# Mixture-of-experts rows added in memory block by block, first loads moved, ranks by two products

### What does this kernel compute?

```python
x = x + latent_attention(layernorm(x))     # 32 heads, low-rank queries, keys and values, rotary, causal
x = x + ffn(layernorm(x))

def ffn(x):
    x = x + grouped_attention(rms(x) * ln_w)             # 32 query heads, 8 key heads of 64, rotary, causal
    h = rms(x) * ff_ln_w
    topv, topi = top_k(h @ wg, 4)                        # 16 experts, 4 for each token
    weights = zeros.at[topi].set(softmax(topv))
    a = silu(einsum('bsd,edh->bseh', h, w1)) * einsum('bsd,edh->bseh', h, w3)
    y = einsum('bseh,ehd->bsed', a, w2)
    return x + einsum('bsed,bse->bsd', y, weights)
```

### What does the change do?

Six things change together. (1) The tiles and first loads of an attention belong to an object made ahead of the input stage, which issues the loads ahead of its last batch's stores; to make room, some tiles of the second input stage share memory, and its raw weights come in two halves. (2) Ranks come from two products over four tiles at once, with running counts kept by VectorE; the positions for the final gather are no longer worked out. (3) A sorted row has 265 numbers in place of 256: the row, its token, its four experts and four weights. The fills of the sorted area change with it, and two sums in memory are filled with zeros too. (4) In the experts stage VectorE reads the tags of each block (token, weight), the weight enters the product of the two halves, and GpSimd adds the block's output rows to their tokens' rows in one of two sums in memory, by an indirect transfer that adds. (5) TensorE loads both registers at the head of a step. (6) At the end both sums are loaded in four groups and added to the residual.

```diff
+ROW = D + 1 + 2 * TOPK
...
+            with sp.Fori(0, B - 1) as b:
+                store(b, sp.snap(b * NT))
+            sp.wait_ge(stored, 16 * N_STORES * B)
+            following.load_first(sp, hbm["rope_latent"], scratch["q_src"][0], [scratch["k"][0]], [scratch["v"][0]])
+            store(B - 1, (B - 1) * NT)
...
+class AttentionInputs:
+
+
+    def __init__(self, nc, ctx, sems, name, q_slots, k_slots, copies):
+        def sb(tile, shape, dt=F32):
+            return ctx.enter_context(nc.sbuf_tensor(f"{name}_{tile}", shape, dt))
+
+        self.q_src = sb("q_src", [P, q_slots, S], F32R)
+        self.keys = [sb(f"keys{c}", [P, k_slots, S], F32R) for c in range(copies)]
+        self.values = [sb(f"values{c}", [P, NT, HD]) for c in range(copies)]
+        self.rope = sb("rope", [P, 2, NT, DR])
+        self.rope_loaded, self.q_src_loaded = sems("rope_loaded"), sems("q_src_loaded")
+        self.k_loaded = [sems(f"k_loaded{c}") for c in range(copies)]
+        self.v_loaded = [sems(f"v_loaded{c}") for c in range(copies)]
+
+    def load_first(self, sp, rope, q_src, k, v):
+        for n in range(2):
+            sp.dma_start(self.rope[:, n], rope[n].rearrange("(j p) n -> p j n", p=P)).then_inc(self.rope_loaded, 16)
+        sp.dma_start(self.q_src[:].bitcast(F32), q_src).then_inc(self.q_src_loaded, 16)
+        for c, (kk, vv) in enumerate(zip(k, v)):
+            sp.dma_start(self.keys[c][:].bitcast(F32), kk).then_inc(self.k_loaded[c], 16)
+            sp.dma_start(self.values[c][:], vv).then_inc(self.v_loaded[c], 16)
+
+
...
-            sp.dma_start(q_src[:].bitcast(F32), a.scratch["q_src"][0]).then_inc(q_src_loaded, 16)
-            for k in range(2):
-                sp.dma_start(rope[:, k], a.rope[k].rearrange("(j p) n -> p j n", p=P)).then_inc(rope_loaded, 16)
...
-            for c in range(KV):
-                load_keys(c, 0, 0)
-                load_values(c, 0, 0)
...
+            for b in range(B - 1):
+                store(b, b * NT)
+                if b < 2:
+                    sp.wait_ge(w_lo_done, b + 1)
+                    sp.dma_start(raw[:, b].rearrange("p (m n) -> p m n", n=D), wo[b]).then_inc(raw_loaded, 16)
+            sp.wait_ge(q_stored, 32 * B)
+            sp.wait_ge(v_stored, 16 * B)
+            sp.wait_ge(k_stored, 32 * B)
+            following.load_first(sp, hbm["rope_ffn"], scratch["q_src"][0], [scratch["k"][0, c] for c in range(2)],
+                                 [scratch["v"][0, c] for c in range(2)])
+            store(B - 1, (B - 1) * NT)
...
-                for u in range(U):
-                    out = ps_r[g % 2][:, E * u:E * u + E]
-                    nc.tensor.matmul(out, upper[:], member[:, u, :], start=True, stop=(u == 0 and g == 0))
-                    for v in range(u):
-                        nc.tensor.matmul(out, ones[:], member[:, v, :], start=False, stop=(g == 0 and v == u - 1))
-                    if g:
-                        if u == 0:
-                            pe.wait_ge(counted, g)
-                        nc.tensor.matmul(out, ones[:], before[:, g - 1, :], start=False, stop=True)
-                nc.tensor.matmul(ps_r[g % 2][:, 448:448 + E], ones[:], member[:, 0, :], start=True, stop=True).then_inc(ranked, 1)
+                nc.tensor.matmul(ps_r[g % 2][:, 0:U * E], upper[:], member[:].rearrange("p u e -> p (u e)"), start=True, stop=False)
+                pe.wait_ge(counted, g + 1)
+                nc.tensor.matmul(ps_r[g % 2][:, 0:U * E], ones[:], before[:, U * g:U * g + U, :].rearrange("p u e -> p (u e)"),
+                                 start=False, stop=True).then_inc(ranked, 1)
 
...
-                then(nc.vector.tensor_reduce(group_sum[:], member[:].rearrange("p u e -> p e u"), AX_X, ALU.add))
+                for u in range(U):
+                    t = U * g + u
+                    last = nc.vector.tensor_tensor(before[:, t + 1, :], before[:, t, :], member[:, u, :], ALU.add)
+                    if u < U - 1:
+                        then(last)
+                last.then_inc(counted, 1)
+                dve.wait_ge(counted, g + 1)
...
-            def gather_rows(g):
-                mine = slice(U * TOPK * g, U * TOPK * (g + 1))
-                then(nc.vector.tensor_tensor(hot[:], along(chosen[:].rearrange("p t k -> p (t k)")[:, mine]),
-                                             across(numbers[:], U * TOPK), ALU.is_equal))
-                then(nc.vector.tensor_tensor(picked[:], hot[:], across(skipped[:], U * TOPK), ALU.mult))
-                then(nc.vector.tensor_reduce(gather_f[:], picked[:], AX_X, ALU.add))
-                then(nc.vector.scalar_tensor_tensor(out=gather_f[:], in0=gather_f[:], scalar=float(P),
-                                                    in1=rank[:].rearrange("p t k -> p (t k)")[:, mine], op0=ALU.mult, op1=ALU.add))
-                then(nc.vector.tensor_copy(gather_row[:, mine], gather_f[:]))
-
...
                         if not first or c:
                             sp.wait_ge(x_turned, base + c)
+                            sp.wait_ge(tagged, base + c)
                         load(c + 3, named(sp, 1, 3, 0, c, N_BLOCKS) if first else named(sp, 1, 7, j, c, N_BLOCKS))
-                    if not first or c == 3:
-                        sp.wait_ge(y_done, base + (c - 2))
-                        if c == 3:
-                            store(i, 0)
-                        else:
-                            store(j, c + 1)
                     if first and c:
...
             trips(sp, body)
-            for c in range(1, BODY_E):
-                sp.wait_ge(y_done, BLOCKS - 3 + c)
-                store(TRIPS - 1, c)
+            for c in range(BODY_E):
+                sp.wait_ge(y_stored[c], 16 * TRIPS)
+            sp.wait_ge(x1_added, B)
             for g in range(B):
-                sp.wait_ge(combined, NT * TOPK * (g + 1))
-                sp.dma_start(out[g].rearrange("(j p) d -> p j d", p=P), x_res[:, NT * g:NT * g + NT, :]).then_inc(stored, 16)
+                for n, t in enumerate((x1, sum_rows)):
+                    if g:
+                        sp.wait_ge(combined, 2 * (g - 1) + n + 1)
+                    sp.dma_start(t[:].rearrange("p (t d) -> p t d", d=D), sums[n][0:CAP].rearrange("(g t p) d -> g p t d", g=B, p=P)[g])\
+                        .then_inc(sum_loaded[n], 16)
+                if g:
+                    sp.dma_start(out[g - 1].rearrange("(j p) d -> p j d", p=P), x_res[:, NT * g - NT:NT * g, :]).then_inc(stored, 16)
+            sp.wait_ge(combined, 2 * B)
+            sp.dma_start(out[B - 1].rearrange("(j p) d -> p j d", p=P), x_res[:, NT * (B - 1):, :]).then_inc(stored, 16)
             sp.wait_ge(stored, 16 * B)
 
         @block.gpsimd
...
+            def add_rows(c, base, earlier):
+
+
+                wait_alone(pool, y_done, base + (c + 1), passed)
+                if earlier is not None:
+                    wait_alone(pool, y_stored[(c + 2) % BODY_E], earlier, passed)
+                nc.gpsimd.indirect_dma_start(out=sums[c % 2], out_offset=bass.IndirectOffsetOnAxis(ap=token[:, c:c + 1], axis=0),
+                                             in_=y[c][:], in_offset=None, compute_op=ALU.add).then_inc(y_stored[c], 16)
+
+            def add_x1(g):
                 pool.wait_ge(x1_loaded, 16 * (g + 1))
                 xr = x_res[:, NT * g:NT * g + NT, :].rearrange("p t d -> p (t d)")
                 nc.gpsimd.tensor_tensor(xr, xr, x1[:], ALU.add).then_inc(x1_added, 1)
...
-            for c in range(BODY_E):
-                pool.wait_ge(y_stored[c], 16 * TRIPS)
-            for n in range(TILES * TOPK):
-                t, k = n // (NT * TOPK) * NT + n % NT, n % (NT * TOPK) // NT
-                if n >= GATHERS:
-                    wait_alone(pool, combined, n - GATHERS + 1, passed)
-                m = TOPK * t + k
-                nc.gpsimd.indirect_dma_start(out=taken[n % GATHERS][:], out_offset=None, in_=expert_rows,
-                                             in_offset=bass.IndirectOffsetOnAxis(ap=gather_row[:, m:m + 1], axis=0))\
-                    .then_inc(taken_done[n % GATHERS], 16)
+
+            def body(i, j, base):
+                first = j is None
+                this, previous = (16, None) if first else (pool.snap(i * 16 + 16), pool.snap(i * 16))
+                for c in range(BODY_E):
+                    if first:
+                        add_x1(c)
+                    add_rows(c, base, previous if c < 2 else this)
+
+            trips(pool, body)
 
...
                 for c in range(BODY_E):
+                    mine = named(pe, 0, 0, 0, c, E) if first else named(pe, 0, 4, j, c, E)
+                    if not first or c >= 2:
+                        older = named(pe, 0, 0, 0, c - 2, E) if first else named(pe, 0, 2, j, c, E)
                     if not last or c + 1 < BODY_E:
                         turn_rows(c + 1, base, i)
                     if not first or c >= 2:
```

(144 more changed lines are left out.)

74 lines of the change are left out of this document (37 added, 37 removed).

### Where does the old version spend its time?

One profiled execution on the slowest core, in us unless ns is written; L12 is line 12 of the kernel. 1 busy time (PEld: TensorE's weight loads), 2 busy tenths in 40 slices (PEclk: granted clock), 3 DMA queues, 4 the chain that ended last, 5 costly groups with the idle time before them and its releaser, 6 DMA issues. The chain is left out here.

```text
span 2551.8 us, 50251 instructions
## 1 busy us (share of the span) xinstructions
PE 2126.6 (83%) x13318; PEld 1658.2 (65%) x13319; DVE 1477.8 (58%) x4478; ACT 1253.9 (49%) x3705; POOL 1024.7 (40%) x1578
## 2 busy tenths in 40 slices
PE   7759999999999999665899999999999871888840
PEld 5447877877877777454677777777777660556530
DVE  2456666666666666475666676666666552233323
ACT  2326666666666666333566665656566540222210
POOL 0134434344344444264555555555555365100026
PEclk9979999999999999877899999999999955999985
DMA  7159300000000000245201000000100152222224
GB/s 195 53 173 346 121 12 10 0 0 21 2 0 12 10 0 0 104 155 178 82 15 33 14 16 24 23 14 16 35 13 18 31 194 99 88 70 71 71 70 130
DMA packets 126780, 160.79 MB, mean 63 GB/s; under 512 B 14864, under 2 KB 108816, under 8 KB 125712
## 3 DMA queue, kind: packets, MB, share of 16 engines
q1 hardware_dynamic: 120592, 143.50, 17.6%
q0 software_dynamic: 6144, 16.79, 2.1%
HBM read 81.08 MB, written 79.17 MB: 63 GB/s over the span
## 5 line engine op out<-in xcount | busy, mean ns | idle before, releaser
L596 POOL TENSOR_SCALAR la_probs<-la_probs,la_inverse 128x512 f32<-128x512 f32 (+3 forms) x512 | 262.8, 532 | 371.7 <-DVE la_inverse L892 371.7
L596 POOL TENSOR_SCALAR ga_probs<-ga_probs,ga_inverse 128x512 f32<-128x512 f32 (+3 forms) x512 | 262.9, 532 | 251.2 <-DVE ga_inverse L892 249.9
L884 DVE CUSTOM_DVE_ANT_0 la_probs<-la_ps_s,mask 128x512 f32<-128x512 f32 (+3 forms) x512 | 240.4, 489 | 202.5 <-PE la_ps_s L658 196.5
L787 ACT ACTIVATE ga_probs<-ga_probs,ga_neg_max 128x512 f32<-128x512 f32 (+3 forms) x512 | 284.7, 556 | 123.8 <-DVE ga_neg_max L884 123.8
L884 DVE CUSTOM_DVE_ANT_0 ga_probs<-ga_ps_s,mask 128x512 f32<-128x512 f32 (+3 forms) x512 | 235.2, 485 | 164.4 <-PE ga_ps_s L658 163.6
L787 ACT ACTIVATE la_probs<-la_probs,la_neg_max 128x512 f32<-128x512 f32 (+3 forms) x512 | 285.5, 558 | 68.9 <-DVE la_neg_max L884 68.8
L658 PE MATMUL la_ps_s<-la_keys,la_qt_hi 128*128 128x512 f32 (+3 forms) x1024 | 260.6, 342 | 7.6 <-DMA la_keys<-scratch_lk 4.0
L583 POOL TENSOR_TENSOR ga_q_tok<-ga_rot_a,ga_rot_b 128x512 f32<-128x512 f32 x128 | 163.6, 1278 | 157.6 <-DVE ga_rot_b L867 156.1
L673 PE MATMUL ga_ps_t<-ident,ga_probs 128*128 128x128 f32 x1280 | 208.2, 278 | 1.9 <-ACT ga_probs_t L796 0.9
L658 PE MATMUL ga_ps_s<-ga_keys,ga_qt_hi 128*128 128x512 f32 (+3 forms) x512 | 181.7, 368 | 31.1 <-DVE ga_neg_max L884 16.2
L673 PE MATMUL la_ps_t<-ident,la_probs 128*128 128x128 f32 x1280 | 202.0, 273 | 1.8 <-POOL la_probs L596 0.8
(11 more groups left out here) (289 smaller groups left out, 5491.3 us busy)
## 6 DMA issues: line engine op xcount, KB each, us to landing
scratch_sorted_rows<-mask SPq DMA_DIRECT2D x16, 2048.0 KB, 17.4
ex_rows<-scratch_sorted_rows SPq DMA_DIRECT2D x80, 128.0 KB, 2.0
scratch_expert_rows<-ex_y SPq DMA_DIRECT2D x80, 128.0 KB, 1.7
ga_keys<-scratch_fk SPq DMA_DIRECT2D x34, 256.0 KB, 2.6
scratch_fk<-fi_k_stack SPq DMA_DIRECT2D x8, 1024.0 KB, 4.6
w_lo<-in_L_ffn_w SPq DMA_DIRECT2D x8, 1024.0 KB, 12.9
ga_q_src<-scratch_fq SPq DMA_DIRECT2D x5, 1024.0 KB, 4.7
ga_values<-scratch_fv SPq DMA_DIRECT2D x34, 128.0 KB, 2.0
```

The source lines that it names most:

```text
L596: last = nc.gpsimd.tensor_scalar(pr, pr, inverse[k % P_RING][:, c:c + 1], 1.0, ALU.mult, ALU.mult)
L787: last = nc.scalar.activation(pr, pr, ACT.Exp, scale=-1.0, bias=neg_max[k % P_RING][:, q:q + 1], accum_out=total[k % P_RING][:, SUM_COL[q] ...
L884: nc.vector.tensor_tensor_reduce(out=probs[k % P_RING][:, P_OFF[q]:P_OFF[q] + nk], in0=ps_s[(3 * k + n) % 2][:, col:col + nk], in1=mask[:, ...
```

### How long did it take before?

| what | us |
|---|---|
| time, median of 3 (2548.59 to 2551.94) | 2550.89 |
| the profiled execution's own time | 2553.57 |
| its span | 2551.8 |
| busy TensorE / VectorE / ScalarE / GpSimd | 2126.6 / 1477.8 / 1253.9 / 1024.7 |
| one block of the experts stage, by four steps of the chain (2416.92 to 2431.74) | 3.70 |
| TensorE busy from 2300 to 2400 (granted clock 1.00) | 83.3 |
| a 512 KB load of `x1`, issue to landing | 3.9 |
| a 512 KB store of the output, issue to landing | 3.5 |

### What was expected?

TensorE was taken to bound the expert blocks before, a loop of VectorE's tags and GpSimd's adding transfers after. Expert loss, end, attention loads and routing: 58 - 57 - 18 - 8 = -25 us, so 2526 us, range 2470 to 2620 us.

### Did it help?

The edit cost 3.5% of the run time.

The changed kernel took 2640.68 us (median of 4, 2639.98 to 2644.20), the kernel before 2551.41 us beside it: a ratio of 1.0353, interval 1.0335 to 1.0371. It is 89 us slower, where 25 us faster was forecast and 2620 us was the top of the range.

What follows compares the result with a forecast made beforehand.

Steps and rivals of the forecast that it cites:

- The circle: Experts stage: VectorE's tags await GpSimd's added rows and precede the next copy, one turn per block, put at 4.45 us.
- the tags' 0.45 us: Experts stage, each block: estimated time of VectorE's three small tag operations and their waits, 0.45 us.
- copy of the block: Experts stage, each block: VectorE's copy of a finished block, counted at 0.42 us.
- the stage's growth: Experts stage: a loss of 0.75 us on each of some 77 blocks, 58 us.
- The gap to the issue: Experts stage, each block: GpSimd's gap before an indirect transfer, counted at 0.30 us.
- The landing: Experts stage, each block: adding transfer from issue to landing, put at 3.3 us; no row shows the cost of adding.
- The strongest way to the other side: Experts stage: adding transfers land only after 5 us, a block takes 6.15 us, the whole about 2657 us; no separate chance.
- The end of the run: After the last product: 89.8 us, nearly all 64 gathers, becomes about 33 us of loads, additions and store, saving 57 us.
- The earlier stages: Before the experts: first loads of both attentions run under the last batch, saving 18 us; routing saves 8 us.
- the waits of 13.5 and 17.2 us: Ahead of the two attentions: 18 us of these waits counted as gone, the rest being stores and barriers.
- Routing: Routing stage: loses gather rows and many small products, but GpSimd's row scatters set its end; 8 us saved.
- The registers at the head of a step: Experts stage, TensorE: could hide most of a 42.7 us issue wait over 78 blocks, but counted as worth nothing.

### Why was the prediction wrong?

**The main cause.** The changed kernel is 89 us slower because VectorE and GpSimd's adding transfers wait for each other once in every block: VectorE tags a block only when the rows added four blocks earlier have landed, since the tags overwrite the slot from which that transfer reads its tokens, and copies out the next finished block only behind those tags. A turn takes 5.75 us where a block took 3.70 us, and the experts stage grows by 150.8 us. With the token moved to its slot only when the block is copied out, so that the tags wait for no adding transfer, the kernel took 2465.97 us: 175 us less than the changed kernel and 0.9669 (0.9653 to 0.9685) of the kernel before. With nothing but the copy put ahead of the tags it took 2479.36 us.

**The circle was found, its size was missed.** The prediction named this circle and its terms, and put a block at 4.45 us. The failed step is the size of three of those terms. Two were taken from transfers that do something else or guessed above them, and the tags' 0.45 us was an estimate that rested on no row. Measured, the terms are (means over 52 turns of the changed kernel; the landing is a median):

| term of one turn | predicted, us | measured, us |
|---|---|---|
| copy of the block | 0.42 | 0.42 |
| end of the copy to the issue of the transfer | 0.30 | 0.92 |
| issue to landing of an adding transfer | 3.3 | 3.8 |
| landing to the end of the tags | 0.45 | about 0.6 (0.2 to the first, 0.36 the three) |
| sum | 4.47 (written as 4.45) | 5.73 |

Over some 77 blocks the missing 1.3 us are 100 us, against 93 us by which the stage's growth was off (150.8 where 58 was forecast). The profiled times miss the forecast by 112 us in all: these 93, 18 in the earlier stages and 1 at the end.

**The gap to the issue** was the worst term, by proportion. The 0.30 us came from a line of the final gather, where GpSimd issued one transfer right behind another. In the circle GpSimd stands idle for some 4 us ahead of each transfer, behind two waits, and the issue then comes 0.92 us after the copy on average; where the transfer writes without adding it is 0.93 us, so adding is not the reason. Nor is the length of the idle time: near the end of the stage, after 1.97 and 1.47 us of it, the gap is 0.88 and 0.87 us. A gap between back-to-back instructions is no measure of an issue that has to wait. How the 0.9 us divide between waking up and passing the two waits was not tried.

**The landing** was put at 3.3 us, above the 2.4 to 2.7 us of plain transfers, and said to rest on no row. Adding costs 1.4 us more: without adding, the same transfers landed in 2.4 us, the turn fell to 4.35 us, and the kernel took 2536.37 us in one run. Of the 1.4 us, GpSimd's own issue is 0.6 (1.56 us busy with a transfer in place of 0.96). By itself the adding is no limit: with the wait moved, the same 3.8 us transfers passed at 3.33 us a block. The Trainium skill, DMA: Bandwidth & Descriptors, Rules for kernel authors, says that an accumulating transfer reads its destination and writes it later, with nothing that holds the bytes between, so that another access must wait for its semaphore. The 3.8 us against 2.4 agree with a read ahead of the write; that an unordered addition is lost was not tried here.

**The strongest way to the other side** was, in the prediction, a landing after 5 us, at 2657 us, and its range ended below that case, at 2620 us. The time, 2640.68 us, came out close to 2657 us by luck: the landing was 3.8 us, and two other terms were longer than counted.

**The end of the run** was right: the gathers' 89.8 us shrink to 34.0 us, a saving of 55.8 us where 57 was forecast. Four rounds of two loads of the sums and two additions of 1.23 us, with loads of 4.1 and 5.0 us beside one another, are what was counted.

**The earlier stages** gave 8.2 us in place of 26. With their loads issued ahead, the two attentions' first products come 5.9 and 5.3 us sooner, 11 us where 18 was counted: of the waits of 13.5 and 17.2 us ahead of them, 7.5 and 11.7 us stay, at TensorE's own sequencer when the stage begins. From its first product to that of the next input stage, the latent attention took 2.9 us longer (906.0 before, 907.4 to 908.9 in the five traces with the change); the cause stays open. Routing gained nothing (+0.5 us): its first scatter came 3.2 us sooner within the stage (17.7 to 14.5 us after its first product), but from first to last scatter it took 89.0 us in place of 85.5. The 29th of them took 5.6 us to issue, in all five traces with the change, where the longest before took 1.97 us; that is more than the difference, and its reason was not looked for. The prediction said itself that GpSimd's 64 row scatters set the end of routing, so shorter work on TensorE and VectorE is worth little there, and the 8 us that it counted contradicted that.

**The registers at the head of a step**, in which TensorE keeps the blocks' expert numbers, were counted as nothing. No run put them back alone in the changed kernel, but its TensorE waits 126.5 us for VectorE, which speaks for that count. With the circle gone their place is worth 43.9 us (2509.91 us with the loads just ahead of the products, 2465.97 us with them at the head). So the change held two gains, of 44 and 56 us, and one wait that took more than both.

**The clock** is not the cause. The granted clock fell from 1.00 to 0.90 in the stage, TensorE at times on the lower of its levels of 1.2 and 2.4 GHz, while TensorE was busy for 64 of 100 us. In the run without adding it was at 1.00 from 2300 to 2400 us, and the turn was shorter by 1.4 us, no more than the landing lost. TensorE's products are not a term of the turn: VectorE stood idle for 0.4 us in 300 ahead of its copies of them.

### What carries over to other kernels?

When a pipeline's buffers come in a ring, follow each wait for a slot around to the operation that feeds it: if the wait stands ahead of that operation on the same engine, the whole latency of the transfer goes into the period. An in-order engine should do what starts a transfer first and what waits for an older one last; here that order alone was worth 161 us. Price each term of such a circle from a row in which the engine also has to wait and the transfer does the same work, and where there is none, widen the range upward: terms left out of a circle only lengthen it.

### What did the runs show of the hardware?

An indirect transfer of 128 rows of 1 KB that adds cost more than one that writes at each point that was measured. GpSimd is busy 1.56 us with it in place of 0.96, and it lands in 3.8 us in place of 2.4. The software queue, from 2150 to 2400 us (packets, MB, share of 16 engines), first with adding (the late token, 69 transfers), then without (54 transfers):

```profile
q0 software_dynamic: 9858, 8.98, 31.9%
```

```profile
q0 software_dynamic: 2592, 7.08, 7.9%
```

That is 143 packets a transfer against 48, and of the engines' time 0.46% against 0.15% of the stretch a transfer: about three times as much for the same 130 KB.

GpSimd issued an indirect transfer 0.30 us behind the one before when nothing held it up, but some 0.9 us after the copy that released it when it had stood idle behind two waits. The last adding transfers of the changed kernel show both (timeline, columns as above):

```profile
2599.36 1.56 POOL L1617 DMA_INDIRECT scratch_sums<-ex_y,ex_token  x1 [0.30 <-issue]
...
2601.59 0.42 DVE L1769 COPY ex_y<-ex_ps_y 128x256 f32<-128x256 f32 x1 [4.09 <-PE ex_ps_y L1675]
...
2602.89 1.56 POOL L1617 DMA_INDIRECT scratch_sums<-ex_y,ex_token  x1 [1.97 <-DVE ex_y L1769]
...
2604.63 0.42 DVE L1769 COPY ex_y<-ex_ps_y 128x256 f32<-128x256 f32 x1 [2.22 <-PE ex_ps_y L1675]
2605.92 1.56 POOL L1617 DMA_INDIRECT scratch_sums<-ex_y,ex_token  x1 [1.47 <-DVE ex_y L1769]
```

From the end of a copy to the issue are 0.88 us (2602.01 to 2602.89) and 0.87 us (2605.05 to 2605.92).
